# Eight-chunk convolution and routed feed-forward: weight tails moved, routing reordered, five more identity products

## The edit

The tails of experts 5 and 7 move from chunk 0 and 1 of VectorE's program to chunk 2, behind chunk 0's slots and weights. VectorE's order of tails becomes 0 to 4, 6, 5, 7, and TensorE's counts follow it. `top_two(0)` goes ahead of `stats_t(0)`, and `residual(1, 1)` ahead of `scale_gap(0)`. `rank(0)` comes after three steps of the third chunk's first half instead of six. There are seven identity products instead of two around the hand-over from the first phase to the second.

```diff
--- before.py
+++ after.py
@@ -372,14 +372,14 @@
                 if n >= 2:
                     pe.wait_ge(t_copied, n - 1)
                 else:
-                    pe.wait_ge(w_lo_ready, n + 5)
+                    pe.wait_ge(w_lo_ready, 5 + 2 * n)
                 rows = ps_t[n % 2].rearrange("p (t g c) -> p t g c", t=4, g=QUADS)
                 for g in range(QUADS):
                     last = nc.tensor.transpose(rows[:, :, g, :], xq(n, g), ident[:])
                 last.then_inc(t_rows_ready, 1)
                 if n == BATCHES[b][0]:
                     if b < 2:
-                        pe.wait_ge(w_lo_ready, 7 + b)
+                        pe.wait_ge(w_lo_ready, 6 + 2 * b)
                     else:
                         pe.wait_ge(slots_ready, b - 1)
                 at = (n - BATCHES[b][0]) * TT * E
@@ -475,11 +475,11 @@
             pe.wait_ge(pick_ready, 1)
             for n in range(CHUNKS):
                 if n == 2:
-                    conv(n, 0, range(0, 6))
+                    conv(n, 0, range(0, 3))
                     pe.wait_ge(upper_ready, 1)
                     pe.wait_ge(consts_ready, 1)
                     rank(0)
-                    conv(n, 0, range(6, HB))
+                    conv(n, 0, range(3, HB))
                 else:
                     conv(n, 0)
                 if n + 1 < CHUNKS:
@@ -497,14 +497,15 @@
                     for e in range(3, E):
                         centre(e)
 
-            keep_warm(ps_y0, 1)
+            keep_warm(ps_y0, 2)
             rows_and_logits(CHUNKS - 1)
+            keep_warm(ps_y0, 3)
             pe.wait_ge(w_lo_ready, E)
             pe.wait_ge(down_loaded, 16)
             pe.wait_ge(table_ready, 1)
             transpose_z(0)
             rank(LAST - 1)
-            keep_warm(ps_y0, 1)
+            keep_warm(ps_y0, 2)
             at = {0: [expert_of(0, 0), expert_of(0, 1)]}
             for u in range(UNITS + 2):
                 if u < UNITS:
@@ -970,27 +971,27 @@
                 if n == 2:
                     slots(0)
                     write_weights(0)
+                    weight_tails(5)
+                    weight_tails(7)
                 residual(n, 0)
                 if n == 0:
                     shift_x(2)
                     weight_tails(4)
                     stats_x(4)
-                    weight_tails(5)
                     residual(0, 1)
                     stats_x(5)
                     variance_x(3)
                     weight_tails(6)
-                    weight_tails(7)
                 if n == 1:
                     stats_x(7)
                     variance_x(4)
+                    top_two(0)
                     stats_t(0)
                     variance_t(0)
-                    top_two(0)
                     order_pair(0)
                     halve_gap(0)
+                    residual(1, 1)
                     scale_gap(0)
-                    residual(1, 1)
                 if n == 2:
                     shift_x(3)
                     rounding_constants()
```

## The program it belongs to

```python
x = x + relu(conv3x3(layernorm(x), groups=8) + bias)        # x: 16 x 16 x 16 x 128
flat = layernorm(x).reshape(4096, 128)                      # then, with t = x as tokens:
logits = flat @ router_w.T                                  # 8 experts
topk_vals, topk_idx = jax.lax.top_k(logits, 2)
topk_w = jax.nn.softmax(topk_vals, axis=-1)
g = flat @ w_gate[e];  u = flat @ w_up[e]                   # 128 -> 256, for each expert e
y = (silu(g) * u) @ w_down[e]                               # 256 -> 128
out = t + sum over the two chosen experts of topk_w * y     # float32 throughout
```

## Baseline

| | us |
|---|---|
| median of 3 runs (lowest to highest) | 191.96 (191.18 to 192.89) |
| the profiled execution's own time | 190.96 |
| its span | 189.2 |
| TensorE busy | 176.8 (93%) |
| VectorE busy | 121.8 (64%) |
| GpSimd busy | 125.7 (66%) |
| ScalarE busy | 116.5 (62%) |

### One profiled run, no edit

How to read it: one execution, slowest core, us unless ns; L and a number is a source line. 1 busy time by engine, 2 the same in 40 slices (tenths; PEclk the granted TensorE clock), 3 DMA queues, 4 the chain that set the end, 5 groups by cost and what they waited for, 6 DMA issues and landing times.

```text
span 189.2 us, 4669 instructions
## 1 busy us (share of the span) xinstructions
PE 176.8 (93%) x1256; PEld 156.3 (83%) x1256; DVE 121.8 (64%) x492; ACT 116.5 (62%) x252; POOL 125.7 (66%) x143
## 2 busy tenths in 40 slices
PE   6799999999998799999999999999999999999950
PEld 6566789999998677879898889989989899898850
DVE  5657998777698578975565655556555565565530
ACT  3578788887761246556756666666666766667430
POOL 6604356788876787777767747654477877777575
PEclk9879999999999969999999999999999999999996
DMA  6999960111111464536644876664225545642110
GB/s 187 297 399 388 377 189 31 32 44 49 58 45 44 94 139 94 159 102 181 177 132 133 269 145 184 178 183 121 67 61 150 149 119 155 171 113 100 53 45 30
DMA packets 22408, 26.69 MB, mean 141 GB/s; under 512 B 4064, under 2 KB 16996, under 8 KB 22384
## 3 DMA queue, kind: packets, MB, share of 16 engines
q1 hardware_dynamic: 18032, 17.72, 33.5%
q0 software_dynamic: 4064, 8.60, 13.2%
q10 hardware_dynamic: 288, 0.07, 0.2%
HBM read 16.16 MB, written 11.41 MB: 146 GB/s over the span
## 4 chain that ended last, share of the span: by engine, by line
PE 65%; POOL 12%; DVE 8%; issue 6%; DMA 4%; ACT 3%; SPq 0%; DVEq 0%
PE ps_y L461 17%; PE ps_gu L433 10%; PE ps_gu L443 9%; PE ps_gu L438 9%; PE ps_h L451 8%; POOL zsa L1082 7%; PE ps_z L422 4%; PE ps_gu L362 3%; POOL out L1104 3%; DVE wall L700 2%; DVE bn L658 2%; POOL rh L1074 2%; DMA xt<-x_rows 2%; DMA zt<-zsa 1%; DMA zsa<-zr 1%
## 5 line engine op out<-in xcount | busy, mean ns | idle before, releaser
L1091 POOL DMA_INDIRECT zsb<-zt x38 | 37.0, 974 | 19.3 <-DMA zsb<-zt 9.3
L1104 POOL DMA_INDIRECT out<-zt x38 | 37.0, 974 | 14.7 <-issue 10.1
L598 ACT ACTIVATE sg<-ps_gu,zt 128x256 f32<-128x256 f32 x76 | 36.1, 475 | 16.2 <-PE ps_gu L443 12.5
L916 DVE TENSOR_TENSOR hh<-ps_gu,sg 128x512 f32<-128x512 f32 x38 | 26.3, 691 | 28.8 <-ACT sg L598 28.7
L461 PEld LDWEIGHTS ps_y<-wall,hT 128*128 128x128 f32 x304 | 39.5, 191 | 4.8 <-issue 2.0
L461 PE MATMUL ps_y<-wall,hT 128*128 x304 | 40.3, 275 | 1.5 <-ACT hT L605 1.5
L1082 POOL DMA_INDIRECT zsa<-zr x32 | 31.7, 991 | 11.0 <-issue 7.9
L433 PE MATMUL ps_gu<-wall,z_hi 128*128 x76 | 34.2, 450 | 0.3 <-ACT z_hi L592 0.3
L924 DVE SCALAR_TENSOR_TENSOR zt<-ps_y,zt 128x128 f32<-128x128 f32 x76 | 23.2, 346 | 16.3 <-PE ps_y L461 16.3
L362 PE MATMUL ps_gu<-pad,ckw 128*128 128x128 f32 x256 | 31.7, 276 | 0.2 <-ACT pad L559 0.2
L362 PEld LDWEIGHTS ps_gu<-pad,ckw 128*128 128x128 f32 x256 | 29.9, 191 | 1.7 <-ACT pad L559 0.8
(11 more groups left out here) (158 smaller groups left out, 216.5 us busy)
## 6 DMA issues: line engine op xcount, KB each, us to landing
zt<-zsb SPq DMA_DIRECT2D x38, 131.0 KB, 2.2
zt<-zsa SPq DMA_DIRECT2D x38, 67.0 KB, 2.3
xt<-x_rows SPq DMA_DIRECT2D x8, 256.0 KB, 8.2
ew<-gate_up_w SPq DMA_DIRECT2D x8, 256.0 KB, 7.7
xp<-x_pairs SPq DMA_DIRECT2D x8, 256.0 KB, 8.9
zsb<-nulls SPq DMA_DIRECT2D x8, 131.0 KB, 3.7
ckw<-conv_k SPq DMA_DIRECT2D x2, 512.0 KB, 7.9
wall<-down_w SPq DMA_DIRECT2D x1, 1024.0 KB, 11.8
```

What stands on the lines that cost most here:

```text
L598: nc.scalar.activation(sg[u % 2][:, s, :], ps_gu[u % 2][:, s * N:s * N + H], ACT.Silu, scale=zt[:, u % RING, s, RSTD:RSTD + 1]).then_inc(s ...
L916: nc.vector.tensor_tensor(hh[u % 2][:], ps_gu[u % 2].rearrange("p (s c) -> p s c", s=2)[:, :, H:2 * H], sg[u % 2][:], ALU.mult).then_inc(h ...
L1091: nc.gpsimd.indirect_dma_start(zsb, bass.IndirectOffsetOnAxis(row[:, SLOT_B:SLOT_B + 1].bitcast(U32), 0), row, None, bounds_check=last_row ...
L1104: nc.gpsimd.indirect_dma_start(out, bass.IndirectOffsetOnAxis(row[:, TOKEN:TOKEN + 1].bitcast(U32), 0), row[:, ACC:ACC + P], None, bounds_ ...
```

## Timing with the edit

New time over old: 1.0072, so slower.

The change made the kernel slower. The ratio of its time to that of the kernel before is 1.0072, with a 95% interval of 1.0049 to 1.0095, or about 1.4 us. (The plain medians of all 20 runs of each are 193.34 and 191.08 us, 2.3 us apart; the ratio leaves out the runs more than 1.5% above the fastest of their kernel, eight of the changed kernel's, whose mean granted clocks of 0.980 to 0.996 are much like the others', and two of the other's.) The profiled execution took 193.26 us, with a span of 191.5 us and a mean granted clock of 0.995.

A forecast was written before the change was run, and what follows sets the result against it. TensorE was taken to bound both phases, and GpSimd's scatters the way to the hand-over. The likeliest case was 191.96 + 0.1 (chunks 0 to 2) - 1.0 (hand-over) = 191.1 us, range 189.9 to 192.6 us.

The forecast's parts named there:

- 0 to 0.3 us lost in chunks 0 to 2: Chunks 0 to 2: the mask's wait of 0.22 us should go; the two moved tails cost an estimated 0.4 us.
- at full clock unit 0's transposes come 1.7 us sooner, of which 1.0 to 1.1 us are kept: Hand-over: if added products hold 2.4 GHz, unit 1's transposes can start at about 72.7 us, not 73.75.
- The bound by GpSimd's root for chunk 7: Hand-over: VectorE multiplies unit 1's gate only after chunk 7's gap, needing GpSimd's root, which ends at 71.46 us regardless.
- the expert phase is an unbroken TensorE stream and passes that on: Expert phase: TensorE runs without a break, so the 1.0 to 1.1 us kept at the hand-over is passed on.
- the strongest way named for a slower kernel: Hand-over and chunks 0 to 2: products too few to hold the clock, TensorE pays the tails' waits; about 192.4 us.

The follow-up runs named there:

- the kernel before again: The kernel before, unchanged, run once more for a second trace of the hand-over: 190.80 us.

## Review

### Why the prediction was wrong

It forecast 0.9 us faster; the kernel was 0.72% (0.49 to 0.95%), about 1.4 us, slower. Below, "the front" is the part of the change in chunks 0 to 2 (tails, search, residual, rank product); the expert phase is the second phase, whose units of two tiles are held in a ring of eight slots, each free again when GpSimd's scatters out of it have landed; "unit 3" is the start of the fourth unit's transposes.

**The main cause** of the outcome is two losses. The first is in chunks 0 to 2: TensorE waits for expert 5's tail, which delays chunk 1's logits and statistics, and from there a chain of GpSimd scatters without slack carries the delay on (its root for chunk 5 starts 23.2 us behind chunk 1's first scatter with and without the change). Compared at an equal start of TensorE, chunk 1's first scatter came 0.5 to 0.6 us later where that start was late, and 0.9 us later in the changed kernel's own trace, where it was early; unit 3 follows that scatter by 42.9 to 43.1 us in every trace whose clock held. The second is in the expert phase. GpSimd waits there for the landing of its own scatters, falls behind, frees ring slots late, and TensorE waits for tiles: 1.5 us in two recorded waits of the changed kernel's trace, none in that of before, and the two steps between units where they fall took 2.0 us longer than the others. With GpSimd's landing waits moved one unit later in both kernels, the changed one was only 0.10% (give or take 0.32%) over the other. The loss fell by 0.62%, give or take 0.39%, so a part of the 1.4 us hangs on those waits for certain, and most likely the larger part. The spread of the times says the same. With the old landing waits the changed kernel's 20 runs lay between 190.83 and 195.25 us, with the later ones its 12 runs between 190.11 and 192.06; for the kernel with the five products alone it was 189.71 to 193.87 and then 189.61 to 190.87. It is the long times that the later waits take away.

**The step "0 to 0.3 us lost in chunks 0 to 2" failed.** It took TensorE's wait for the mask as gone and 0.4 us for the tails. In the changed kernel's trace the mask's wait grew from 0.22 to 0.77 us and expert 5's tail alone cost 0.61 us. The mask came a microsecond sooner on VectorE (26.39 against 27.43 us), but TensorE asked for it 1.6 us sooner: its start was 1.0 us earlier in this trace, and the rank product stands three steps of about 0.22 us sooner. With the front moved and the five products left out, TensorE started late and had no such wait, so there the step was right about the mask; it still waited 0.59 us for the tail. With the tails back in their old place the mask came at 27.39 us, and TensorE waited 0.81 us for it: the tails gone from ahead of the mask are what brings it sooner, and the same tails then hold up chunk 1. The step did foresee that an earlier start of chunk 0's scatters would not pass GpSimd's half-way root (it waited 1.48 us there instead of 0.44), but took chunk 1's statistics as unmoved. They follow TensorE's logits, came 0.57 us later, and so the root moved 0.56 us later and pushed every scatter behind it. The prediction's own first sentence, that GpSimd's scatters bound the way to the hand-over, was right, and carries this delay through.

**The step "at full clock unit 0's transposes come 1.7 us sooner, of which 1.0 to 1.1 us are kept" failed too: the fall was not there to win back in most traces, and 1.7 us was too much.** In a second trace of the same kernel the granted clock was 1.00 throughout the hand-over, as it was in the kernel before with later landing waits and in both kernels with the moved front but without added products. That is one fall in five traces without the added products and none in six with them; too few to say that they do nothing, enough to say that there was nothing to win back in four of the five. Where the fall was, unit 0's transposes stood 5.69 us behind those of its tiles instead of 5.38 us in the second trace of the same kernel and 4.92 to 4.94 us in the other three without added products: 0.3 to 0.8 us, not 1.7. Unit 1's stood 3.34 us behind GpSimd's last root instead of 2.47 (0.9 us), and unit 3's 43.58 us behind chunk 1's first scatter instead of 42.93 to 43.11 (0.6 us), so the fall cost 0.6 us by then. The 1.7 us is about half of the 3.5 us at half clock, as if every product there took half the time at full clock. They do not: in the changed kernel at full clock two of unit 0's products start 0.40 and 0.50 us behind the ones ahead of them (67.48, 67.88, 68.38 us), with the weight loads idle 0.23 and 0.30 us ahead of them for issue, against 0.43 us at half clock; and its transposes then waited 0.45 us for VectorE's hh.

**The bound by GpSimd's root for chunk 7 held.** The prediction held that unit 1's transposes come no sooner than about 2.3 us behind that root's start, since VectorE multiplies unit 1's gate only after it; they came 2.4 to 2.5 us behind it in seven traces at full clock, with the front alone or the products alone among them, and 2.6 to 2.7 us in the three with the products and the earlier rank together, the changed kernel among them. But the root itself had moved, from 70.41 to 71.02 us, with the front's delay, and so the gain went back: 73.71 us against 73.75.

**The step "the expert phase is an unbroken TensorE stream and passes that on" failed.** It holds for one trace, not for the next: from unit 3 to TensorE's end, over the same work, ten traces took between 103.8 and 104.9 us and that of the changed kernel 106.1. TensorE is busy 82.4 of the 84 us from 100 to 184 us in the trace of before, and the forecast did not ask what fed it. Of the strongest way named for a slower kernel, the tails' waits came true and the low clock did not, and the waits for tiles were not in it.

What stays open: why the five products alone cost 0.55% (0.21 to 0.88%) with the old landing waits, when with the later ones they stood at 0.9977 (0.9951 to 1.0003). GpSimd's first scatter of the expert phase stood at the same distance from unit 3's transposes, within 0.1 us, in the kernel before again and in the products' kernels. That the loss goes through the waits is shown; what makes them cost more in one kernel than in another is not. The front's own price in time is not measured apart from them either: with the later waits the front alone stood at 1.0033 (1.0010 to 1.0056) and the kernel before at 1.0012, 0.21% less, give or take 0.30%; its 0.5 to 0.6 us are read from the traces. TensorE's earlier start in all three traces with only the products (chunk 0's rows at 21.2 to 21.4 us) comes from the kernel's first 11 us: there and in the changed kernel's trace two pairs of 128x512 products from 8.3 to 9.4 us on took 1.02 us each, and in the seven other traces the first of the two took 1.15 to 1.92 us. It does not hang on the products alone, since the changed kernel started at 21.71 us and, with only GpSimd's later waits different, at 22.71 us; whether they make it more likely is not known.

### What to carry to other kernels

A wait that a move takes away must be looked for again at the new place: bringing a consumer forward by three steps needs its producer forward by as much, and a piece of work put "behind" something still has readers that now wait for it. A stretch at half clock is worth less than half its length when other engines or issue set part of its pace. Before a loss in one profile is worked on, look at a second profile of the same kernel; here the clock's fall that five products were added for was absent from the next one. And an engine that looks fully busy for a hundred microseconds may sit two microseconds from a stall: follow the ring slot back to who frees it, and see what that engine itself waits for.

### What the runs showed of the hardware that had not been expected

The granted clock of one and the same kernel differs between executions. In the first trace of the kernel before it was 0.80 and 0.86 of full speed in the stretches 5 to 10 and 10 to 15 us and 0.50 (1.2 GHz) between 67 and 69 us; in the second 0.82 and 0.84, and 1.00 (2.4 GHz) at the hand-over. TensorE had not idled longer than 0.8 us at a time between 60 us and the fall, and was busy 0.41 and 0.68 us of the two microseconds from 64 to 66 us. With the moved front and no added products it was busy 0.40 and 0.57 us of the same two, and the clock stayed at 1.00. The Trainium skill says, in "TensorE: Matmul & The Clock Gate", section "What's actually happening", that the number of slow products at a kernel's start varies from run to run. The traces here agree: a pair of 128x512 products at 8.4 us took 1.02 us in the changed kernel, and the same pair at 9.15 us 1.91 us in that kernel with the later landing waits, although the two programs differ only in GpSimd's waits of the expert phase.

The landing of one indirect scatter varies enough to matter. In the changed kernel GpSimd's waits for the landings of scatters two units or one unit old added up to 13.4 us, in the kernel before to 9.3 us in one trace and 5.9 us in the next, and with the tails back in their places to 3.5 us. The longest landing in the changed kernel's chain took 4.75 us where an output scatter took 2.10 us:

```profile
92.09 4.75 DMA zsb<-zt
```

The Trainium skill says, in "DMA: Bandwidth & Descriptors", section "Issuing engines are not separate DMA queues", that transfers of all issuing engines share the same 16 DMA engines. The trace fits it, since tile loads run beside the scatters all through this phase, but no run here took the loads away.
